# Score pass of a graph network: edge positions and lengths brought to all partitions by DMA instead of TensorE products

## The chip, the cores and the metric

The kernel runs on one core of one Trainium2 chip. The metric is the device time of one execution in microseconds (us), the median of the runs shown. Engines: PE is TensorE, DVE is VectorE, ACT is ScalarE, POOL is GpSimd, SP is SyncE; PEld is TensorE's loading of weights.

## What is computed

Four layers of a graph network over 6250 nodes of 128 values and 106250 edges. The change lies in the first layer, an attention with eight heads of 16 values:

```python
q = (x @ Wq.T + bq).reshape(n, H, HD)
k = (x @ Wk.T + bk).reshape(n, H, HD)
v = (x @ Wv.T + bv).reshape(n, H, HD)
attn = jnp.einsum('ehd,ehd->eh', q[row], k[col]) / math.sqrt(HD)
edge_bias = jax.nn.silu(edge_length @ We1.T + be1) @ We2.T + be2
attn = attn + edge_bias
cut = 0.5 * (jnp.cos(edge_length * math.pi / CUTOFF) + 1.0)
cut = cut * (edge_length < CUTOFF).astype(jnp.float32)
attn = attn * cut
attn_exp = jnp.exp(attn - jnp.max(attn, axis=0, keepdims=True))
```

An edge's score is the product of a row of `q` (at one end) with a row of `k` (at the other), plus a bias that comes from the edge's length alone. After this layer come two attention layers and two graph convolutions, which the change doesn't touch.

## The kernel before

**Order of work.** Edges are sorted by one end (a counting sort, stage `load_src`), so that 128 edges in a row, a tile, belong to few neighbouring nodes. There are R = 126 groups of G = 7 tiles, W = 896 edges in a group, and SLOTS = 3 groups are in work at a time. Every later stage (a second sort, two attentions, two convolutions) also runs over tiles of 128 edges, and each fetches one row per edge with an indirect DMA that POOL issues, one for each tile.

**Ahead of the score pass** stands `rows_by_group` (lines 910 to 983): the sorted edges are loaded as 126 rows of 896, DVE makes keys, positions `rel` (an edge's node less the first node of its tile) and run borders, and SP writes `rel_rows` to memory. Then `rows_to_columns` (985 to 1016) turns three of these rows into columns on PE, and ACT copies the products out at L1007: `other`, `rel`, `rel_bf` and `weight` (the length).

**The score pass** is `edge_scores` (1057 to 1326), one program for each engine, with semaphores between them. `pipelined` (97) calls on each engine prepare(group + 1), finish(group), and the sort steps `place` of another order beside them. For one group:

- POOL (L1139) gathers the seven tiles' rows of `k` and `v` (1 KB an edge) into one of three slots of `rows`. Ahead of the first it waits until that slot's last group was multiplied (`consumed`) and spilled (`spill_done`).
- ACT `columns_and_windows` (1099) copies the group's seven columns of positions and lengths into a slot (L1102, L1104) and issues seven loads of a window of 128 rows of `q` (L1110). `hidden_layer` (1112) makes the silu of all lengths (L1118) from the bank `ps_len`.
- PE `spread_columns` (1178): seven products with the identity lay the positions of each tile on all partitions (L1183, into `ps_rel`), seven more the lengths (L1190, into `ps_len`). `expand_windows` (1194): seven products of one-hot and window (L1200) give each edge its row of `q` in `ps_x`, and seven (L1206) give the biases. It waits until the group before was multiplied, as `ps_x` is there once:

```python
pe.wait_ge(hot_ready, gi + 2)
pe.wait_ge(win_loaded[s], (16 * G) * (i + 1))
pe.wait_ge(consumed, gi + SLOTS)
```

- DVE `one_hot` (1234) compares `ps_rel` with the partition's number (L1237), `score` (1240) multiplies and sums (L1249, L1251, L1255) and hands out the next indices (L1245). `place` (1258) is a part of the second sort, one group in three groups' time; its L1268 is a comparison of the same kind and size, with its input in SBUF as bf16.
- SP `three_groups` (1153) spills each gathered group's values to memory (L1157), reports a spill that has landed (`spill_done`), and loads two rows for `place` on all partitions once in three groups (L1164, L1166).

The banks of PSUM are taken by `ps_rel`, `ps_x` and `ps_len` (two each), `ps_place` and `ps_bias`.

Of the kernel before, what the change touches and what calls it, by code (L numbers as in the profile page):

```python
# [17 lines left out]
P = 128  # L18
N = 6250
E = 106250  # L20
D = 128
# [115 lines left out]
class Order:  # L137


    def __init__(self, nc, name, keep, edges, by_tile):  # L140
# [4 lines left out]
        self.rel_rows = nc.dram_tensor(f"rel_rows_{name}", [R, 8, P], BF16).ap()  # L145
# [5 lines left out]
        self.weight = sb("weight", [P, T])  # L151
        if by_tile:
            self.rel_flat = nc.dram_tensor(f"rel_flat_{name}", [R, W], BF16).ap()
            self.flags = nc.dram_tensor(f"flags_{name}", [T, 4, P], F32).ap()
        else:
            self.rel_bf = sb("rel_bf", [P, T], BF16)
            self.start = sb("start", [R, W])
            self.end = sb("end", [R, W])
            self.has_start = sb("has_start", [1, R])
            self.has_end = sb("has_end", [1, R])  # L160
# [755 lines left out]
def rows_by_group(nc, c, o):  # L916

    with stage(nc, f"rows_{o.name}") as st:
# [5 lines left out]
        rel_ones = st.sb("rel_ones", [R, 8, P], BF16)  # L924
        loaded, steps, based, based2, turned, tail_ready = (
            st.sem(n) for n in ("loaded", "steps", "based", "based2", "turned", "tail_ready"))
        edge_keys = o.payload.rearrange("(r w) f -> r w f", w=W)
        ps_flag = st.ps("flag", [P, 2, P])
        with nc.Block() as block:
            @block.sync  # L930
            def _(sp):
# [3 lines left out]
                with nc.allow_non_contiguous_dma(reason="one key per row"):  # L935
# [7 lines left out]
                sp.wait_ge(steps, 8)  # L943
                sp.dma_start(o.rel_rows.rearrange("r g e -> r (g e)"),
                             rel_ones[:].rearrange("r g e -> r (g e)")).then_inc(based2, 16)
                sp.wait_ge(based2, 48)

            @block.vector
            def _(dve):
# [4 lines left out]
                link(dve.memset(rel_ones[:], 1.0))  # L954
# [9 lines left out]
                link(dve.tensor_copy(rel_ones[:, 0:G, :], rel[:].rearrange("r (g e) -> r g e", e=P)))  # L964
# [10 lines left out]
            @block.tensor  # L975
            def _(pe):
                pe.wait_ge(steps, 14)
# [79 lines left out]
def edge_scores(nc, c, o, name, table, table_w, window, window_w, spill, spill_at, scores, heads, mode, k, early, counts):  # L1057


    with stage(nc, name) as st:  # L1060
        idx = st.sb("idx", [P, SLOTS, G], I32)
        rel = st.sb("rel", [P, SLOTS, G], BF16)
# [5 lines left out]
        ps_rel, ps_x = st.ps("rel", [P, 8, P]), st.ps("x", [P, 8, P])  # L1068
# [8 lines left out]
        (idx_staged, rel_staged, spread, hot_ready, expanded, consumed, reduced, scored, spill_done, pool_go, multiplied,  # L1077
         leaked) = (
            st.sem(n) for n in ("idx_staged", "rel_staged", "spread", "hot_ready", "expanded", "consumed", "reduced",
                                "scored", "spill_done", "pool_go", "multiplied", "leaked"))  # L1080
        gathered, win_loaded, spilled = ([st.sem(f"{n}{s}") for s in range(SLOTS)]
                                         for n in ("gathered", "win_loaded", "spilled"))
        bias_mode = mode == "dot"
        if bias_mode:
            length = st.sb("length", [P, SLOTS, G])
# [7 lines left out]
            ps_len, ps_bias = st.ps("len", [P, 8, P]), st.ps("bias", [P, G, H0])  # L1093
            len_staged, len_spread, hid_ready, biased = (
                st.sem(n) for n in ("len_staged", "len_spread", "hid_ready", "biased"))
        with nc.Block() as block:
            @block.scalar
            def _(act):
                def columns_and_windows(i, s):
# [27 lines left out]
                pipelined(act, R // SLOTS, SLOTS, columns_and_windows, hidden_layer)  # L1127
# [17 lines left out]
            def _(sp):  # L1145
# [24 lines left out]

                with sp.Fori(0, EG - 1) as i:
# [5 lines left out]
            def _(pe):  # L1177
                def spread_columns(i, s):
                    gi = SLOTS * i + s
                    pe.wait_ge(rel_staged, gi + 1)  # L1180
                    pe.wait_ge(hot_ready, gi + 1)
                    for j in range(G):
                        mm = pe.matmul(ps_rel[:, j, :], rel[:, s, j:j + 1].to_broadcast([P, P]), c.ident_bf[:],  # L1183
                                       start=True, stop=True)
                    mm.then_inc(spread, 1)
                    if bias_mode:
                        pe.wait_ge(len_staged, gi + 1)
                        pe.wait_ge(hid_ready, gi + 1)
                        for j in range(G):
                            mm = pe.matmul(ps_len[:, j, :], length[:, s, j:j + 1].to_broadcast([P, P]), c.ident[:],  # L1190
                                           start=True, stop=True)
                        mm.then_inc(len_spread, 1)

                def expand_windows(i, s):
# [35 lines left out]
                pipelined(pe, R // SLOTS, SLOTS, spread_columns, expand_windows, place)  # L1230

            @block.vector
            def _(dve):
                def one_hot(i, s):
                    gi = SLOTS * i + s
                    dve.wait_ge(spread, gi + 1)
                    dve.tensor_scalar(hot_t[:, s], ps_rel[:, 0:G, :], c.lane[:, 0:1], None,  # L1237
                                      ALU.is_equal).then_inc(hot_ready, 1)

                def score(i, s):  # L1240
# [6 lines left out]
                    if mode == "dot":  # L1247

                        dve.tensor_tensor(prod[:], ps_x[:, 0:G, :], rows[:, s, :, 0:D], ALU.mult).then_inc(consumed, 1)  # L1249
# [77 lines left out]


def weighted_sum(nc, c, o, name, acc, alpha, heads, spill=None, table=None):


    with stage(nc, name) as st:
        rows = st.sb("rows", [P, SLOTS, G, D])
        hot, msg = st.sb("hot", [P, SLOTS, G, P]), st.sb("msg", [P, SLOTS, G, D])
        idx = st.sb("idx", [P, SLOTS, G], I32)
        ps_sum = st.ps("sum", [P, SLOTS, 8, P])


        per_slot = lambda n: [st.sem(f"{n}{s}") for s in range(SLOTS)]
        loaded, ready, hot_ready, summed = (per_slot(n) for n in ("loaded", "ready", "hot_ready", "summed"))  # L1340
        pool_go, joined = st.sem("pool_go"), st.sem("joined")

        parts = [acc, st.sb("odd", [P, NP])]
        added = [[st.sem(f"added{s}_{j}") for j in range(G)] for s in range(SLOTS)]
        last_of = [(G - 1) // 2 * 2, (G - 2) // 2 * 2 + 1]
# [1510 lines left out]
```

## Time and profile before

| | |
|---|---|
| median of 3 runs | 8640.08 us (8637.33 to 8642.98) |
| profiled execution, its span | 11206.2 us |
| busy: PE, DVE, POOL, ACT | 5773.8, 5220.5, 6057.7, 2132.6 us |
| score pass in the profiled execution | gathers from 1799.77 us to about 3305 us |
| bytes moved by DMA | 797.39 MB |

The profiled execution took 1.297 times the median, so its stretches are longer than those of the runs that are timed. Durations of single instructions and their distances are read from it. A window's row gives its length, each engine's busy time with the count of instructions, the TensorE clock that was granted (1 is 2.4 GHz, 0.5 is 1.2 GHz), the busy share of the 16 DMA engines and GB/s. In a timeline, a piece has its start, its length, engine, line, what it does, and the idle time ahead of it with what ended it.

### The profile page before, as it was taken

The page shows a single profiled execution, that of the slowest core. Times are in us where ns is not written, and L with a number is a line of the kernel's source. Part 1 is how long each engine was busy: PE and PEld are TensorE (multiplying, and loading weights), DVE is VectorE, ACT ScalarE, POOL GpSimd, SP SyncE. Part 2 cuts the span into 40 slices and gives each one's busy share as a digit, 9 for nine tenths or more (in the row PEclk, how much of TensorE's full clock was granted, in tenths as well). Part 3 has the DMA queues.
Part 4 walks back from the last instruction along what each step waited for, and adds up shares of the span by engine and source line. Part 5 has one row for each costly group of instructions (what it writes and reads, how often), then busy time and mean ns, then how long its engine had stood idle before and what let it go on. Part 6 is the DMA issues. An engine that isn't in the chain of part 4 may idle for free. (4 is left out here: it accounts for less than half of the span.)

```text
span 11206.2 us, 124019 instructions
## 1 busy us (share of the span) xinstructions
PE 5773.8 (52%) x32444; PEld 5100.8 (46%) x32444; DVE 5220.5 (47%) x16881; ACT 2132.6 (19%) x4701; POOL 6057.7 (54%) x6231
## 2 busy tenths in 40 slices
PE   6555555777761266652555554365663333333333
PEld 5444444776661255542554544355552333333333
DVE  7545554444454266662555555244444333333334
ACT  1111111111111255541333344111111000000000
POOL 2555554555557544444444442555552666656664
PEclk8555556777775566666777776555555556565556
DMA  1000003565541133333333333233321222221111
GB/s 32 9 9 8 9 3 107 173 176 172 171 141 31 47 101 103 106 86 95 91 94 89 95 92 45 56 64 64 65 60 31 46 46 47 47 50 46 46 46 46
DMA packets 994448, 797.39 MB, mean 71 GB/s; under 512 B 425298, under 2 KB 867712, under 8 KB 993760
## 3 DMA queue, kind: packets, MB, share of 16 engines
q1 hardware_dynamic: 538308, 378.36, 13.0%
q0 software_dynamic: 211104, 354.07, 12.8%
q10 hardware_dynamic: 244600, 60.13, 2.4%
q8 instruction: 153, 2.51, 0.1%
q14 instruction: 283, 2.32, 0.1%
HBM read 696.34 MB, written 95.58 MB: 71 GB/s over the span
## 5 line engine op out<-in xcount | busy, mean ns | idle before, releaser
L1677 PE MATMUL conv_ps_sum<-conv_hot,conv_rows 128*128 128x128 f32 x3528 | 755.0, 390 | 1605.1 <-DVE conv_hot L1611 1002.8
L1677 PEld LDWEIGHTS conv_ps_sum<-conv_hot,conv_rows 128*128 128x128 f32 x3528 | 691.6, 293 | 1666.9 <-DVE conv_hot L1611 1080.3
L582 POOL DMA_INDIRECT payload_src<-load_src_pay,load_src_at_i x879 | 897.3, 1021 | 855.9 <-DVE load_src_at_i L546 601.9
L1795 POOL DMA_INDIRECT attend_rows<-xl_table,dst_other x879 | 829.8, 944 | 891.8 <-DVE attend_msg L2027 609.2
L1139 POOL DMA_INDIRECT scores_rows<-kv_table,scores_idx x882 | 843.7, 957 | 701.1 <-DVE scores_prod L1249 313.2
L1795 POOL DMA_INDIRECT attend_rows<-h_table,dst_other x879 | 830.1, 944 | 633.6 <-PE attend_ps_sum L1872 243.1
L1582 POOL DMA_INDIRECT conv_rows<-x_table,dst_other x879 | 836.8, 952 | 603.5 <-issue 247.8
L1582 POOL DMA_INDIRECT conv_rows<-conv_table,dst_other x879 | 837.1, 952 | 467.6 <-issue 247.5
L1624 DVE TENSOR_TENSOR acc<-acc,conv_ps_sum 128x128 f32 x1008 | 291.2, 289 | 1695.0 <-DMA attend_rows<-h_table,dst_other 822.6
L1855 PE MATMUL attend_ps_x<-attend_win,attend_hot_t 128*128 128x136 f32 (+1 forms) x3528 | 759.6, 322 | 421.1 <-issue 210.9
L713 POOL DMA_INDIRECT payload_dst<-place_dst_pay,place_dst_at_i x585 | 569.4, 973 | 577.5 <-DVE place_dst_at_i L857 394.1
L1855 PEld LDWEIGHTS attend_ps_x<-attend_win,attend_hot_t 128*128 128x128 f32 x3528 | 677.0, 264 | 427.0 <-issue 408.0
L1872 PE MATMUL attend_ps_sum<-attend_hot,attend_rows 128*128 128x128 f32 x1764 | 412.4, 424 | 438.9 <-DVE acc L2047 329.9
L2047 DVE TENSOR_TENSOR acc<-acc,attend_ps_sum 128x128 f32 x1764 | 504.2, 286 | 258.6 <-remote 92.2
L1872 PEld LDWEIGHTS attend_ps_sum<-attend_hot,attend_rows 128*128 128x128 f32 x1764 | 378.3, 324 | 522.4 <-issue 521.7
L1872 PE MATMUL attend_ps_sum<-attend_hot,attend_msg 128*128 128x128 f32 x1764 | 339.6, 358 | 522.0 <-DVE acc L2047 465.2
L1872 PEld LDWEIGHTS attend_ps_sum<-attend_hot,attend_msg 128*128 128x128 f32 x1764 | 301.4, 260 | 567.7 <-issue 532.0
L1190 PE MATMUL scores_ps_len<-const_ident,scores_length 128*128 128x128 f32 x1764 | 396.5, 413 | 289.3 <-ACT scores_hidden L1118 169.7
L1992 DVE SCALAR_TENSOR_TENSOR attend_mix<-attend_ps_x,att_wide 128x408 f32<-128x408 f32 x378 | 181.4, 484 | 740.6 <-DMA spill<-scores_rows 582.3
L1941 ACT ACTIVATE attend_hot_t<-attend_rel_all,const_minus_lane 128x896 f32<-128x896 bf16 x252 | 261.6, 1038 | 1321.8 <-DMA spill<-scores_rows 965.1
L1190 PEld LDWEIGHTS scores_ps_len<-const_ident,scores_length 128*128 128x128 f32 x1764 | 368.3, 316 | 307.9 <-issue 307.9
L771 PE MATMUL place_dst_ps_look<-place_dst_tab,place_dst_lo_t 128*128 128x50 f32 x1176 | 247.9, 394 | 457.5 <-issue 319.0
(469 smaller groups left out, 14765.2 us busy)
## 6 DMA issues: line engine op xcount, KB each, us to landing
attend_win<-xr_table SPq DMA_DIRECT2D x882, 68.0 KB
scores_win<-q_table ACTq DMA_DIRECT2D x882, 64.0 KB
spill<-scores_rows SPq DMA_DIRECT2D x126, 448.0 KB
place_dst_rows<-spill SPq DMA_DIRECT2D x126, 448.0 KB
attend_rel_all<-rel_flat_dst SPq DMA_DIRECT2D x252, 224.0 KB
place_dst_key_all<-key_rows_dst SPq DMA_DIRECT2D x84, 448.0 KB
x_nodes<-early_keys SPq DMA_DIRECT2D x42, 448.0 KB
place_dst_low_all<-low_rows_dst SPq DMA_DIRECT2D x84, 224.0 KB
```

What stands on the lines that cost most here:

```text
L582: pool.indirect_dma_start(o.payload, bass.IndirectOffsetOnAxis(ap=at_i[:, t:t + 1].bitcast(U32), axis=0), pay[:, t, :], None).then_inc(sca ...
L713: pool.indirect_dma_start(o.payload, bass.IndirectOffsetOnAxis(ap=at_i[:, t:t + 1].bitcast(U32), axis=0), pay[:, t, :], None).then_inc(sca ...
L1139: pool.indirect_dma_start(rows[:, s, j, :], None, table, bass.IndirectOffsetOnAxis(ap=idx[:, s, j:j + 1].bitcast(U32), axis=0)).then_inc(g ...
L1190: mm = pe.matmul(ps_len[:, j, :], length[:, s, j:j + 1].to_broadcast([P, P]), c.ident[:], start=True, stop=True)
L1582: pool.indirect_dma_start(rows[:, g % deep, t % G, :], None, table, bass.IndirectOffsetOnAxis(ap=o.other[:, t:t + 1].bitcast(U32), axis=0) ...
L1624: dve.tensor_tensor(at, at, ps_sum[:, n, j, :], ALU.add).then_inc(added, 1)
L1677: mm = pe.matmul(ps_sum[:, g % near, j, :], rows[:, g % deep, j, :], hot[:, g % near, j, :], start=True, stop=True)
L1795: pool.indirect_dma_start(rows[:, g % RING, t % G, :], None, table, bass.IndirectOffsetOnAxis(ap=o.other[:, t:t + 1].bitcast(U32), axis=0) ...
L1855: mm = pe.matmul(ps_x[:, bank, at:at + window_w], hot_t[:, g % 2, j, :], win[:, g % 3, j, :], start=True, stop=not two_sided)
L1872: mm = pe.matmul(ps_sum[:, j, :], what, hot[:, g % 2, j, :], start=True, stop=True)
L1941: act.activation(out, rel_all[:, g % 2, :].rearrange("p (j e) -> p j e", e=P), ACT.Square, bias=c.minus_lane[:, 0:1]).then_inc(squared_t, 1)
L2047: dve.tensor_tensor(at, at, ps_sum[:, j, :], ALU.add).then_inc(added, 1)
```

## The change

`rows_by_group` writes two flat tables to memory, the positions of each group as bf16 and the lengths as float32, in place of `rel_rows`; `rows_to_columns` turns two rows instead of three and makes two column tables instead of four. In `edge_scores` SP loads a group's row of each table onto all 128 partitions, two groups ahead, and DVE's comparison and ACT's silu read these. PE's `spread_columns` is gone with ACT's two copies. The four banks that come free give `ps_x` three sets, one a slot, so that `expand_windows` waits for the group three before. A function that nothing calls (`weighted_sum`) is deleted too.

```diff
-        self.rel_rows = nc.dram_tensor(f"rel_rows_{name}", [R, 8, P], BF16).ap()
-        self.weight = sb("weight", [P, T])
+        self.rel_flat = nc.dram_tensor(f"rel_flat_{name}", [R, W], BF16).ap()
...
-            self.rel_bf = sb("rel_bf", [P, T], BF16)
+            self.length_flat = nc.dram_tensor(f"length_flat_{name}", [R, W], F32).ap()
...
-                sp.wait_ge(steps, 8)
-                sp.dma_start(o.rel_rows.rearrange("r g e -> r (g e)"),
-                             rel_ones[:].rearrange("r g e -> r (g e)")).then_inc(based2, 16)
-                sp.wait_ge(based2, 48)
+                sp.wait_ge(flats_ready, 2)
+                sp.dma_start(o.length_flat, o.length[:]).then_inc(flat_out, 16)
+                sp.dma_start(o.rel_flat, rel_bf[:]).then_inc(flat_out, 16)
+                sp.wait_ge(flat_out, 32)
...
-                link(dve.memset(rel_ones[:], 1.0))
...
-                link(dve.tensor_copy(rel_ones[:, 0:G, :], rel[:].rearrange("r (g e) -> r g e", e=P)))
+                dve.tensor_copy(rel_bf[:], rel[:]).then_inc(flats_ready, 1)
+                dve.tensor_copy(o.length[:], rows[:, :, 2]).then_inc(flats_ready, 1)
...
-            (rows[:, :, 1], [o.other[:, 0:T]]), (rel[:], [o.rel[:], o.rel_bf[:]]), (rows[:, :, 2], [o.weight[:]])],
-            [(o.real[:], rows[:, :, 3]), (o.length[:], rows[:, :, 2])])
+            (rows[:, :, 1], [o.other[:, 0:T]]), (rel[:], [o.rel[:]])],
+            [(o.real[:], rows[:, :, 3])])
...
-        rel = st.sb("rel", [P, SLOTS, G], BF16)
+        rel_all = k["spare"][:, 4 * W:4 * W + SLOTS * W // 2].bitcast(BF16).rearrange("p (s w) -> p s w", s=SLOTS)
+        length_all = st.sb("length_all", [P, SLOTS, W])
...
-        ps_rel, ps_x = st.ps("rel", [P, 8, P]), st.ps("x", [P, 8, P])
+        ps_x = st.ps("x", [P, SLOTS, 8, P])
...
-                    act.copy(rel[:, s], group(o.rel_bf, gi)).then_inc(rel_staged, 1)
-                    if bias_mode:
-                        act.copy(length[:, s], group(o.weight, gi)).then_inc(len_staged, 1)
...
-                        act.wait_ge(len_spread, gi + 1)
+                        act.wait_ge(length_in[s], 16 * (i + 1))
                         act.wait_ge(biased, gi + 1)
-                        act.activation(hidden[:], ps_len[:, 0:G, :], ACT.Silu, bias=k["be1"],
-                                       scale=k["we1"]).then_inc(hid_ready, 1)
+                        act.activation(hidden[:], length_all[:, s].rearrange("p (g e) -> p g e", e=P), ACT.Silu,
+                                       bias=k["be1"], scale=k["we1"]).then_inc(hid_ready, 1)
...
+                def rows_of_edges(i, s):
+                    at = bass.ds(SLOTS * i + s, 1)
+                    sp.dma_start(rel_all[:, s % SLOTS], o.rel_flat[at, :].to_broadcast([P, W])
+                                 ).then_inc(rel_in[s % SLOTS], 16)
+                    sp.dma_start(length_all[:, s % SLOTS], o.length_flat[at, :].to_broadcast([P, W])
+                                 ).then_inc(length_in[s % SLOTS], 16)
+
                 def three_groups(i, more):
                     for s in range(SLOTS):
                         gi = SLOTS * i + s
+                        if more or s + 2 < SLOTS:
+                            sp.wait_ge(hot_ready, gi + 1)
+                            sp.wait_ge(hid_ready, gi + 1)
+                            rows_of_edges(i, s + 2)
                         sp.wait_ge(gathered[s], (16 * G) * (i + 1))
...
+                rows_of_edges(0, 0)
+                rows_of_edges(0, 1)
...
-                def spread_columns(i, s):
...
+                def nothing(i, s):
+                    return
...
-                    pe.wait_ge(consumed, gi + SLOTS)
+                    pe.wait_ge(consumed, gi + 1)
                     for j in range(G):
-                        mm = pe.matmul(ps_x[:, j, 0:window_w], hot_t[:, s, j, :], win[:, s, j, :], start=True, stop=True)
+                        mm = pe.matmul(ps_x[:, s, j, 0:window_w], hot_t[:, s, j, :], win[:, s, j, :], start=True, stop=True)
...
-                    dve.wait_ge(spread, gi + 1)
-                    dve.tensor_scalar(hot_t[:, s], ps_rel[:, 0:G, :], c.lane[:, 0:1], None,
+                    dve.wait_ge(rel_in[s], 16 * (i + 1))
+                    dve.tensor_scalar(hot_t[:, s], rel_all[:, s].rearrange("p (g e) -> p g e", e=P), c.lane[:, 0:1], None,
                                       ALU.is_equal).then_inc(hot_ready, 1)
```

## Rows read from the trace of the kernel before

**Rows 1.** Windows: the score pass's gathers, and the sum of all seven such stretches.

```profile
1800.00:3305.00 1505.00, 1116.86 (x6959) 1035.59 (x6960) 702.78 (x1574) 165.77 (x379) 843.34 (x882) 0.71 0.59 173
...
sum 10327.00, PE 5284.99 PEld 4689.61 DVE 4590.20 ACT 1882.79 POOL 5972.01; mean PE 755.00 PEld 669.94 DVE 655.74 ACT 268.97 POOL 853.14
```

**Rows 2.** Timeline of POOL in the score pass: gathers one after another.

```profile
2516.81 0.94 POOL L1139 DMA_INDIRECT scores_rows<-kv_table,scores_idx  x1 [4.09 <-DVE scores_prod L1249]
2518.06 1.11 POOL L1139 DMA_INDIRECT scores_rows<-kv_table,scores_idx  x1 [0.30 <-issue]
2519.48 0.95 POOL L1139 DMA_INDIRECT scores_rows<-kv_table,scores_idx  x1 [0.30 <-issue]
```

**Rows 3.** Timeline 2506 to 2517 us, all engines: two engines wait for PE's report.

```profile
2508.87 1.63 PE L1206 MATMUL scores_ps_bias<-we2t,scores_hidden 128*128 128x8 f32 x14
...
2514.75 1.10 ACT L1118 ACTIVATE scores_hidden<-scores_ps_len,be,we 128x896 f32<-128x896 f32 x1 [10.87 <-remote]
2514.84 0.17 DVE L1245 COPY scores_idx<-src_other 128x7 int32 x1 [7.03 <-remote]
```

**Rows 4.** Window 1840 to 3300 us: PE, PEld, DVE, ACT, POOL busy, clock, DMA share, GB/s.

```profile
1840.00:3300.00 1460.00, 1099.17 (x6844) 1018.57 (x6843) 688.56 (x1554) 160.10 (x366) 817.97 (x856) 0.71 0.59 173
```

**Rows 5.** Groups by line, 1840 to 3300 us: busy us, mean ns, idle before, releasers.

```profile
L1139 POOL DMA_INDIRECT scores_rows<-kv_table,scores_idx x856 | 818.1, 956 | 642.3 <-DVE scores_prod L1249 301.2 <-issue 276.2 <-SPq L1161 57.3
L1190 PE MATMUL scores_ps_len<-const_ident,scores_length 128*128 128x128 f32 x1713 | 385.0, 413 | 271.1 <-ACT scores_hidden L1118 151.6 <-issue 119.3
L1183 PE MATMUL scores_ps_rel<-const_ident_bf,scores_rel 128*128 128x128 bf16 x854 | 96.2, 263 | 20.1 <-issue 20.1
L1237 DVE TENSOR_SCALAR scores_hot_t<-scores_ps_rel,const_lane 128x896 f32<-128x896 f32 x123 | 141.0, 1147 | 54.6 <-remote 41.5 <-issue 7.5 <-PE scores_ps_rel L1183 0.2
L1268 DVE TENSOR_SCALAR x_nodes<-x_nodes,const_lane 128x896 f32<-128x896 bf16 x41 | 27.7, 676 | 0.0
L1104 ACT COPY scores_length<-src_weight 128x7 f32 (+1 forms) x122 | 23.8, 195 | 0.0
```

**Rows 6.** Timeline of ACT: the last two copies of the turn ahead of the pass.

```profile
1792.20 3.61 ACT L1007 CAST src_rel_bf<-turn_src_ps_turn 128x882 bf16<-128x882 f32 x1
1795.38 2.00 ACT L1007 COPY src_weight<-turn_src_ps_turn 128x882 f32<-128x882 f32 x1
```

**Rows 7.** Timeline of DVE in the turn: the copy that moves into the stage ahead.

```profile
1788.20 0.99 DVE L1015 COPY length_row<-rows_src_rows 126x896 f32<-126x896 f32 x1
```

**Rows 8.** Timeline of DVE: comparisons and products of numbers that lie in SBUF.

```profile
1803.74 0.63 DVE L1308 TENSOR_SCALAR acc<-acc 126x896 f32<-126x896 f32 x1
...
1805.64 0.63 DVE L1311 TENSOR_SCALAR acc<-length_row 126x896 f32<-126x896 f32 x1
...
2518.38 0.68 DVE L1268 TENSOR_SCALAR x_nodes<-x_nodes,const_lane 128x896 f32<-128x896 bf16 x1
2518.97 1.14 DVE L1237 TENSOR_SCALAR scores_hot_t<-scores_ps_rel,const_lane 128x896 f32<-128x896 f32 x1
```

**Rows 9.** Timeline of POOL in the pass's first us.

```profile
1803.83 1.35 POOL L1139 DMA_INDIRECT scores_rows<-kv_table,scores_idx  x1 [0.30 <-issue]
1805.48 0.95 POOL L1139 DMA_INDIRECT scores_rows<-kv_table,scores_idx  x1 [0.30 <-issue]
```

**Rows 10.** DMA issues: out and in, count, KB of one.

```profile
x_nodes<-early_keys SPq DMA_DIRECT2D x42, 448.0 KB
...
x_nodes<-early_lows SPq DMA_DIRECT2D x42, 224.0 KB
```

**Rows 11.** Windows of the pass in which the DMA engines moved most.

```profile
2293.00:2296.00 3.00, 3.00 (x31) 3.00 (x31) 2.81 (x6) 1.28 (x3) 0.78 (x1) 0.97 1.13 340
...
2290.50:2295.50 5.00, 5.00 (x39) 5.00 (x38) 4.09 (x7) 1.15 (x3) 0.28 (x1) 0.81 1.03 308
2290.75:2299.50 8.75, 8.75 (x62) 8.75 (x62) 6.85 (x12) 1.28 (x3) 3.37 (x4) 0.71 0.93 275
```

**Rows 12.** Timeline of SP: the issue of two rows for all partitions.

```profile
2532.30 0.34 SPq L1164 DMA_DIRECT2D x_nodes<-early_keys  x1
2534.10 0.71 SPq L1166 DMA_DIRECT2D x_nodes<-early_lows  x1
```

More of the change, by code:

```diff
@@ L923, in rows_by_group @@
         flag = st.sb("flag", [R, 2])
-        rel_ones = st.sb("rel_ones", [R, 8, P], BF16)
-        loaded, steps, based, based2, turned, tail_ready = (
-            st.sem(n) for n in ("loaded", "steps", "based", "based2", "turned", "tail_ready"))
+        rel_bf = st.sb("rel_bf", [R, W], BF16)
+        loaded, steps, based, based2, turned, tail_ready, flat_out, flats_ready = (
+            st.sem(n) for n in ("loaded", "steps", "based", "based2", "turned", "tail_ready", "flat_out", "flats_ready"))
         edge_keys = o.payload.rearrange("(r w) f -> r w f", w=W)
@@ L976, in _ @@
             def _(pe):
-                pe.wait_ge(steps, 14)
+                pe.wait_ge(steps, 12)
                 pe.transpose(ps_flag[0:1, 0, 0:R], flag[:, 0:1], c.ident[0:R, 0:R])
@@ L1076, in edge_scores @@
         columns_made, rows_free = st.sem("columns_made"), st.sem("rows_free")
[L1077 to L1082, printed above, removed]
+        idx_staged, hot_ready, expanded, consumed, reduced, scored, spill_done, pool_go = (
+            st.sem(n) for n in ("idx_staged", "hot_ready", "expanded", "consumed", "reduced", "scored", "spill_done",
+                                "pool_go"))
+        gathered, win_loaded, spilled, rel_in, length_in = (
+            [st.sem(f"{n}{s}") for s in range(SLOTS)]
+            for n in ("gathered", "win_loaded", "spilled", "rel_in", "length_in"))
         bias_mode = mode == "dot"
         if bias_mode:
-            length = st.sb("length", [P, SLOTS, G])
             hidden, warm = st.sb("hidden", [P, G, P]), st.sb("warm", [P, 1])
@@ L1092, in edge_scores @@
             cut_steps, turn_ready, sined = st.sem("cut_steps"), st.sem("turn_ready"), st.sem("sined")
-            ps_len, ps_bias = st.ps("len", [P, 8, P]), st.ps("bias", [P, G, H0])
-            len_staged, len_spread, hid_ready, biased = (
-                st.sem(n) for n in ("len_staged", "len_spread", "hid_ready", "biased"))
+            ps_bias = st.ps("bias", [P, G, H0])
+            hid_ready, biased = st.sem("hid_ready"), st.sem("biased")
         with nc.Block() as block:
@@ L1098, in _, with windows @@
             def _(act):
-                def columns_and_windows(i, s):
+                def windows(i, s):
                     gi = SLOTS * i + s
                     act.wait_ge(consumed, gi + 1)
-                    act.copy(rel[:, s], group(o.rel_bf, gi)).then_inc(rel_staged, 1)
-                    if bias_mode:
-                        act.copy(length[:, s], group(o.weight, gi)).then_inc(len_staged, 1)
                     _, base = nc.values_load_multi_w_load_instructions(
@@ L1126, in _ @@
                     act.sem_inc(hid_ready, 1)
-                pipelined(act, R // SLOTS, SLOTS, columns_and_windows, hidden_layer)
+                pipelined(act, R // SLOTS, SLOTS, windows, hidden_layer)
             @block.gpsimd
@@ L1177, in _ @@
             def _(pe):
-                def spread_columns(i, s):
[L1179 to L1192, printed above, removed]
+                def nothing(i, s):
+                    return
                 def expand_windows(i, s):
@@ L1229, in _ @@
                     pe.sem_inc(biased, 1)
-                pipelined(pe, R // SLOTS, SLOTS, spread_columns, expand_windows, place)
+                pipelined(pe, R // SLOTS, SLOTS, nothing, expand_windows, place)
             @block.vector
@@ L1247, in score @@
                     if mode == "dot":
-                        dve.tensor_tensor(prod[:], ps_x[:, 0:G, :], rows[:, s, :, 0:D], ALU.mult).then_inc(consumed, 1)
+                        dve.tensor_tensor(prod[:], ps_x[:, s, 0:G, :], rows[:, s, :, 0:D], ALU.mult).then_inc(consumed, 1)
                         dve.wait_ge(consumed, gi + (SLOTS + 1))
```

147 lines of the change are left out of this document (2 added, 145 removed).

## The prediction, made before the change was run

> **What bounds the kernel now.** I read the windows first, then POOL's timeline, then the score pass by line, its DMA windows last. The thing to see is that the profiled execution can't be taken at its own length. Its span, 11206.2 us, is its whole time, 1.297 times the median of the runs. Seven stretches in which POOL fetches or scatters rows hold 10327.0 us of it, the score pass about 1505 [rows 1]; 879.2 us lie between them. These stretches issue 6 x 879 + 882 = 6156 indirect DMAs (879 tiles hold edges, the pass runs 882). If the gaps between stretches last as long in a timed run, 8640.1 - 879.2 = 7760.9 us are left for them, 1.261 us each. The timeline shows what one costs where nothing holds POOL up: 2516.81 to 2518.06, 1.25 us from start to start, of which 0.95 are work [rows 2]. 6156 x 1.25 = 7695 us, so only some 66 us of a timed run are unexplained by POOL's issue, in all seven stretches together.
>
> So the longer waits of the profile are largely its own. In the pass the biases' products end at 2510.50, yet ACT and DVE, which wait for products of PE, both start at about 2514.8 after 10.87 and 7.03 us of idleness [rows 3]: the report came some 4 us after the last product shown. Over 1840 to 3300 us, 122 groups at 11.97 us each, PE is busy 9.01 us a group, DVE 5.64, ACT 1.31 [rows 4]; POOL spends 642.3 us idle, 301.2 of it until DVE's product [rows 5]. In a timed run I take the pass to be POOL's: 7 x 1.25 = 8.75 us a group.
>
> **The change part by part.** The pass's work is repeated 126 times, and only what POOL feels counts.
>
> Ahead of the pass: two of ACT's four copies go. The second of the kept ones hands over at 1792.20, the last ends at 1797.38, and POOL's first gather follows that end: -5.2 us [rows 6]. The copy of lengths moves from the turn, where ACT's chain covered it, into DVE's chain of the stage ahead: +1.0 us [rows 7]. The memory writes of the two flat tables take the place of one write there and run beside DVE's chain; without that cover they would cost a transfer of a few us once. Sum: -4.2 us.
>
> PE loses L1190's 385.0 and L1183's 96.2 us [rows 5], 3.94 of 9.01 us a group; what is left, 5.07 us at a mean granted clock of 0.71, would be 7.2 us if all ran at 0.5, still under 8.75. ACT loses two copies of about 0.19 us a group. Three sets of `ps_x` let the expansion run ahead of DVE's product. All this is worth at most the unexplained 66 us if it all lay in this pass, and nothing if none does (a loss is excluded, since only work and a wait go). By its share of the gathers the pass holds 66 x 882 / 6156 = 9.5 us; about 7 of these are existing collisions of the kind below (42 x 0.17) and stay. I take -2.3.
>
> The comparison `one_hot` now reads bf16 from SBUF. DVE has the same one in `place`: L1268 takes 676 ns where L1237 takes 1147 from PSUM [rows 5], so DVE saves 0.47 us a group, hidden. But POOL's gathers beside such instructions are longer: the one that starts at 2518.06, with L1268 at 2518.38, takes 1.11 us and the next comes 1.42 us after it, 0.17 late [rows 2, 8]; L1308 goes with one of 1.35 us, 0.40 late, and L1311 with one of 0.95, not late [rows 8, 9]. The gather beside L1237, at 2519.48, stays at 0.95 [rows 2, 8]. The change makes 126 more such comparisons, and POOL has no slack to hide them: 126 x 0.17 = +21.7 us, between 0 and 126 x 0.40 = +50. I take 0.17, as that is the row of this form.
>
> The Trainium skill, SBUF — State Buffer, section Who interferes with whom, states the rule: a DVE instruction in a two-port mode, a comparison with a scalar among them, locks GpSimd out of their shared ports for the whole instruction. The trace agrees in kind, but with 0.17 to 0.40 us late in two of three cases, not the whole 0.63 to 0.68. By the rule the sum would be about 8719 (the fourth rival).
>
> DMA: a group moves 173 GB/s x 11.97 us = 2.07 MB now [rows 4]; two rows for all partitions, 224 and 448 KB as the like ones of `place` [rows 10], make it 2.76 MB. To fit POOL's 8.75 + 0.17 = 8.92 us a group, the 16 engines must hold 309 GB/s. The trace never asks that for long: its best 3 us moved 340 GB/s, its best 5 us 308, one of 8.75 us 275, with POOL idle for most of it [rows 11]. So the added bytes cost between nothing (at 340: 8.1 us a group) and 126 x (10.04 - 8.92) = +141 us (at 275). I take nothing: in the 275 window the engines were not fed all the time.
>
> SP: two more issues a group, 0.34 and 0.71 us by the like ones [rows 12], and two waits, for a comparison and a silu of the group before. Behind them stand the spill and the report of the spill that POOL's gathers need. Comparison and silu of that group come ahead of its score, which is about due when SP arrives; the next gather to be spilled lands a period later, so some 1.1 us are hidden in 8.9. If that cover failed, at most 126 x 1.1 = 132 us, which I give to the second rival.
>
> Sum: -4.2 - 2.3 + 21.7 = +15.2 us, 8655 us. Its own range goes from 8634 (no collision) to 8690 (0.40 each).
>
> **The rivals.** First, PE's chain is the bound of the pass after all. For it: 9.01 us of PE work a group against 8.75, and 271.1 us of idle time ahead of L1190, most of it until the silu [rows 5], a circle that the change opens. Against: the even 1.261 us a gather, and the late reports. If 45 to all of the 66 us stand here, the time is 8640 - 4 - 66 + 22 = 8592 to about 8613; 8595 if the collisions weigh less. It would lie lower still if the gaps are shorter in a timed run.
>
> Second, slower: the DMA engines become the bound. Its place is POOL's wait for landed rows and spills, and it decides from 309 GB/s down. The pass's share and rate, 173 / 0.59, give 293 GB/s [rows 4], 9.42 us a group, 126 x (9.42 - 8.92) = +63 us on the forecast: 8718; at 275 GB/s 8796. For it: every window of a period's length moved less than is needed [rows 11]. Against: the shares over 1 show that packets overlap. The Trainium skill, DMA: Bandwidth & Descriptors, section Issuing engines are not separate DMA queues, states the mechanism: SP's transfers and GpSimd's run on the same 16 engines and interleave.
>
> Third, nothing that the change does reaches POOL: collisions fall where POOL waits anyway. Then 8640 - 4 = 8636.
>
> Fourth, every comparison holds POOL up for its whole length, as L1308 nearly did with 0.40 of its 0.63 us [rows 8, 9]: 126 x 0.676 = 85 us, 8719. Against it stand L1268's 0.17 and L1311's nothing.
>
> Fifth, the rows come too late and DVE waits for them in the comparison. Two groups ahead is some 17 us, and 0.69 MB at 293 GB/s take 2.3, so I give it almost nothing.
>
> **How the numbers follow.** A measurement tells about 0.2% from no change, 17 us. Forecast 0.38, the rivals 0.25, 0.16, 0.14, 0.05 and 0.02. The forecast's range reaches from no change to +50: 0.20 same, 0.18 slower. The first rival gives 0.21 faster, 0.04 same; the second 0.16 slower; the third 0.02 faster, 0.12 same; the fourth and fifth 0.07 slower. Faster 0.23, same 0.36, slower 0.41. Cases of both signs hold the chance, so the range for 8 in 10 reaches from 8585 (past the first rival's 8592) to 8755 (half way between the second's 8718 and 8796); the likeliest case's own is 8634 to 8690.
>
> **What would show it.** In the changed trace: the turn shorter by ACT's two copies, about 5 us to POOL's first gather; L1190 and L1183 gone; the comparison near 0.68 us; gathers beside it 0.17 us longer, so that their mean rises from 956 ns towards 956 + 170 / 7 = 980; DMA GB/s up by a third at the same pace. POOL waiting for spills or landed rows would speak for the second rival. The prediction is wrong if the time falls by more than 17 us (the pass was not POOL's) or rises by over 50 (DMA or SP).

## The result and the profile after

| | before | after |
|---|---|---|
| median of 20 runs | 8642.65 us (8635.30 to 8648.66) | 8652.65 us (8641.65 to 8660.16) |
| ratio to before | | 1.0013, 95% interval 1.0007 to 1.0019 |
| profiled execution, its span | 11206.2 us | 8648.5 us |

The change costs about 10 us, less than the 0.2% that the prediction took for a measurement's resolution, though the interval lies above 1. This time the profiled execution was not lengthened, so that whole stretches can be read. Busy time by engine, from the page of the changed kernel:

```profile
PE 5367.4 (62%) x29791; PEld 4774.3 (55%) x29791; DVE 5164.8 (60%) x16880; ACT 2091.4 (24%) x4447; POOL 6065.6 (70%) x6231
```

The rows of before that the prediction rests on come from a lengthened execution. The kernel before was therefore profiled again (the first experiment), and that execution had a span of 8640.8 us. The two are compared first by their windows over 1380 to 2470 us, inside both passes (length, busy us of PE, PEld, DVE, ACT, POOL with counts, granted clock, DMA share, GB/s). The changed kernel:

```profile
1380.00:2470.00 1090.00, 858.97 (x4259) 785.98 (x4258) 630.80 (x1540) 137.14 (x121) 829.86 (x848) 0.61 1.01 306
```

The kernel before, second profile; [rows 4] is the same view of the lengthened one:

```profile
1380.00:2470.00 1090.00, 950.49 (x6979) 875.27 (x6979) 701.07 (x1579) 171.49 (x371) 827.61 (x862) 0.84 0.82 234
```

PE, DVE and ACT all lost work, and DMA moves 306 GB/s in place of 234. POOL is as busy as it was, yet it got 848 gathers done in place of 862. The whole pass by POOL's line says by how much (count, busy us, mean ns, idle us before them and its releasers; the first gather's wait for the stage ahead is the 34.7 or 39.2 within it; `issue` stands for a wait for nothing that the profile shows). After:

```profile
L1135 POOL DMA_INDIRECT scores_rows<-kv_table,scores_idx x882 | 864.2, 980 | 305.1 <-issue 252.7 <-DVE scores_idx L1292 34.7 <-DVE scores_prod L1245 8.8
```

Before, second profile:

```profile
L1139 POOL DMA_INDIRECT scores_rows<-kv_table,scores_idx x882 | 848.2, 962 | 307.7 <-issue 257.5 <-DVE scores_idx L1296 39.2 <-DVE scores_prod L1249 8.5
```

The pass, from its first gather to its end, took 864.2 + 305.1 - 34.7 = 1134.6 us against 848.2 + 307.7 - 39.2 = 1116.7. Of the 17.9 us, 16.0 are longer gathers (980 against 962 ns) and 1.9 idle time between them. The wait ahead of the pass is 4.5 us shorter. That leaves +13.4 us; between the two spans there are +7.7, the rest of the program having taken 5.7 us less in this execution, which is within the spread of the runs.

What POOL waited for from 1380 to 2470 us of the changed kernel (total us, times, longest):

```profile
POOL scores_rows L1135 <- issue: 242.7, 790, 1.5
POOL scores_rows L1135 <- DVE scores_prod L1245: 8.8, 29, 0.3
POOL scores_rows L1135 <- SPq L1168: 7.0, 23, 0.3
POOL scores_rows L1135 <- SPq L1176: 1.8, 6, 0.3
```

Waits of 0.3 us are the distance that POOL keeps between any two gathers, so the engines named beside them cost nothing. The groups by line of the same stretch show what answers to [rows 5]: L1190, L1183 and L1104 are gone, and the comparison is now L1233.

```profile
L1233 DVE TENSOR_SCALAR scores_hot_t<-acc,const_lane 128x896 f32<-128x896 bf16 x122 | 87.0, 713 | 15.4 <-issue 9.3
L1264 DVE TENSOR_SCALAR x_nodes<-x_nodes,const_lane 128x896 f32<-128x896 bf16 x40 | 27.3, 682 | 0.0
L1241 DVE COPY scores_idx<-src_other 128x7 int32 x121 | 23.9, 198 | 365.7 <-DMA scores_rows<-kv_table,scores_idx 361.2 <-PE scores_ps_x L1196 4.5
...
L1196 PE MATMUL scores_ps_x<-scores_win,scores_hot_t 128*128 128x128 f32 x1699 | 369.8, 403 | 6.6 <-DVE scores_hot_t L1233 6.0 <-DMA scores_win<-q_table 0.3 <-issue 0.2
```

DVE waits 361.2 us for gathered rows: it is POOL that everybody waits for. One collision in the timeline, POOL first, then DVE:

```profile
1764.05 0.95 POOL L1135 DMA_INDIRECT scores_rows<-kv_table,scores_idx  x1 [0.30 <-issue]
1765.30 1.22 POOL L1135 DMA_INDIRECT scores_rows<-kv_table,scores_idx  x1 [0.30 <-issue]
1766.82 0.95 POOL L1135 DMA_INDIRECT scores_rows<-kv_table,scores_idx  x1 [0.30 <-issue]
...
1765.01 0.69 DVE L1233 TENSOR_SCALAR scores_hot_t<-acc,const_lane 128x896 f32<-128x896 bf16 x1 [0.24 <-issue]
```

The comparison runs from 1765.01 to 1765.70; the gather that starts beside it takes 1.22 us, and the next one comes 0.27 us late.

### The profile page after: what moved, and what is told of

It reads as the page before. It is cut to its first block and busy times, and to the rows that moved or that the text cites. A ratio compares the mean times of both kernels' runs of the same rounds, so it can differ in the third digit from the quotient of the medians.

```text
span 8648.5 us, 118788 instructions
## 1 busy us (share of the span) xinstructions
PE 5367.4 (62%) x29791; PEld 4774.3 (55%) x29791; DVE 5164.8 (60%) x16880; ACT 2091.4 (24%) x4447; POOL 6065.6 (70%) x6231
## 5 line engine op out<-in xcount | busy, mean ns | idle before, releaser
L1507 PE MATMUL conv_ps_sum<-conv_hot,conv_rows 128*128 128x128 f32 x3528 | 827.6, 426 | 1242.3 <-issue 1174.5
L1507 PEld LDWEIGHTS conv_ps_sum<-conv_hot,conv_rows 128*128 128x128 f32 x3528 | 763.2, 327 | 1305.7 <-issue 1246.1
L582 POOL DMA_INDIRECT payload_src<-load_src_pay,load_src_at_i x879 | 869.0, 989 | 439.3 <-issue 285.5
L1135 POOL DMA_INDIRECT scores_rows<-kv_table,scores_idx x882 | 864.2, 980 | 305.1 <-issue 252.7
L460 PE MATMUL load_src_ps_look<-load_src_running,load_src_one_lo_t 128*128 128x50 f32 x1764 | 438.2, 351 | 0.0
L1688 PE MATMUL attend_ps_x<-attend_rows,const_ident 128*128 128x136 f32 x1764 | 411.5, 321 | 0.0
L1202 PE MATMUL scores_ps_bias<-we2t,scores_hidden 128*128 128x8 f32 x1764 | 310.5, 312 | 154.5 <-DVE scores L1251 154.2
L1202 PEld LDWEIGHTS scores_ps_bias<-we2t,scores_hidden 128*128 128x128 f32 x1764 | 309.0, 270 | 171.7 <-issue 170.9
L1196 PE MATMUL scores_ps_x<-scores_win,scores_hot_t 128*128 128x128 f32 x1764 | 383.5, 403 | 23.9 <-DMA scores_win<-q_table 17.6
```

What stands on the lines that cost most here:

```text
L460: pe.matmul(ps_look[:, j, 0:HB], one_lo_t[:, s, j, :], running[:, k, :], start=True, stop=True).then_inc(looked, 1)
L582: pool.indirect_dma_start(o.payload, bass.IndirectOffsetOnAxis(ap=at_i[:, t:t + 1].bitcast(U32), axis=0), pay[:, t, :], None).then_inc(sca ...
L1135: pool.indirect_dma_start(rows[:, s, j, :], None, table, bass.IndirectOffsetOnAxis(ap=idx[:, s, j:j + 1].bitcast(U32), axis=0)).then_inc(g ...
L1202: mm = pe.matmul(ps_bias[:, j, :], hidden[:, j, :], k["we2t"], start=True, stop=True)
L1507: mm = pe.matmul(ps_sum[:, g % near, j, :], rows[:, g % deep, j, :], hot[:, g % near, j, :], start=True, stop=True)
```

## The experiments

The pass is worked out for each as above (busy + idle - the wait ahead of its first gather). Ratios are to the kernel before on the same chip: its median was 8642.65 us beside "after", 8654.92 beside the next three rows and 8643.58 beside the last four. A pass comes from one profiled execution of each kernel, so differences of a few us between passes have no interval.

| kernel | gathers' mean, ns | busy, us | idle, us | pass, us | ratio (95% interval) |
|---|---|---|---|---|---|
| before, second profile | 962 | 848.2 | 268.5 | 1116.7 | one run |
| after | 980 | 864.2 | 270.4 | 1134.6 | 1.0013 (1.0007 to 1.0019) |
| two tensors | 1012 | 892.8 | 269.7 | 1162.5 | 1.0045 (1.0031 to 1.0059) |
| comparison twice | 984 | 867.6 | 270.8 | 1138.4 | 1.0021 (1.0012 to 1.0030) |
| rows loaded once | 974 | 858.8 | 268.6 | 1127.4 | 1.0008 (0.9999 to 1.0017) |
| lane in PSUM | 962 | 848.6 | 272.7 | 1121.3 | 1.0001 (0.9992 to 1.0010) |
| one set of banks | 978 | 862.8 | 269.5 | 1132.3 | 1.0011 (1.0002 to 1.0020) |
| before, rows added | 964 | 850.0 | 271.3 | 1121.3 | 1.0008 (0.9999 to 1.0017) |
| all in PSUM | 946 | 834.2 | 269.9 | 1104.1 | 0.9988 (0.9978 to 0.9997) |

**The kernel before once more.** No edit.

> The kernel before, unchanged, for a second look at its score pass in a profile that may not be lengthened. Collision theory: if this execution has its usual length, the 882 gathers of the pass take about 956 ns each and follow one another at about 1.26 us, so that the pass takes some 1112 us against 1134.6 us after the change; POOL waits for no product of PE or DVE. Rival (PE's chain bounded the pass before, and what it gave back was spent by the change elsewhere): POOL's idle time in the pass is mostly until DVE's product, 40 us or more of it, and the pass takes 1130 us or longer.

Measured: span 8640.8 us, a pass of 1116.7 us (some 5 more than expected), gathers of 962 ns. POOL's waits in 1380 to 2470 us, and two of PE's lines:

```profile
POOL scores_rows L1139 <- issue: 251.7, 826, 0.3
POOL scores_rows L1139 <- DVE scores_prod L1249: 8.5, 28, 0.3
POOL scores_rows L1139 <- SPq L1161: 1.8, 6, 0.3
...
L1190 PE MATMUL scores_ps_len<-const_ident,scores_length 128*128 128x128 f32 x1736 | 306.8, 347 | 76.1 <-ACT scores_hidden L1118 75.3 <-issue 0.6
L1200 PE MATMUL scores_ps_x<-scores_win,scores_hot_t 128*128 128x128 f32 x1757 | 251.1, 301 | 46.9 <-DVE scores_prod L1249 46.6
```

No wait is longer than 0.3 us, where [rows 2] shows one of 4.09 and [rows 5] 301.2 us for DVE's product. PE was not the bound before, and the long waits belonged to that profile.

**Two tensors.**

```diff
-    dve.tensor_scalar(hot_t[:, s], rel_all[:, s].rearrange(...), c.lane[:, 0:1], None, ALU.is_equal)
+    dve.tensor_tensor(hot_t[:, s].rearrange("p g e -> p (g e)"), rel_all[:, s],
+                      c.lane[:, 0:1].to_broadcast([P, W]), ALU.is_equal)
```

> The changed kernel, with the comparison of the pass written with two tensors (the lane numbers are broadcast along the row as the second one) in place of a tensor and a scalar. Collision theory: the gathers beside it are not held up any more, their mean in the pass goes from 979 back to about 955 ns, the pass is some 22 us shorter (126 x 0.17), the time about 8630 us, 0.9987 of the kernel before; the comparison itself gets longer than 713 ns, which nobody feels. Rival (DMA engines or the transfers of the rows cost the time): the gathers' spacing stays, the time stays at about 8652 us, 1.001 of before.

Both theories missed: the kernel got slower. The whole pass by POOL's line, and the comparison from 1380 to 2470 us:

```profile
L1135 POOL DMA_INDIRECT scores_rows<-kv_table,scores_idx x882 | 892.8, 1012 | 304.8 <-issue 252.1 <-DVE scores_idx L1292 35.1 <-SPq L1168 9.7
...
L1233 DVE TENSOR_TENSOR scores_hot_t<-acc,const_lane 128x896 f32<-128x896 bf16 x119 | 129.8, 1090 | 14.9 <-issue 9.4
```

The comparison still held POOL up, and for longer; it takes 1090 ns in place of 713. The 27.9 us that the pass gained over "after" come from the comparison and not from DMA, since this edit changes nothing else; but "a tensor and a scalar" was not what made it collide. The new form still has both operands in SBUF.

The Trainium skill, SBUF — State Buffer, section Who interferes with whom, names this case: a DVE instruction with two SBUF inputs contends with a GpSimd instruction that reads SBUF, and one with at most one such input outside the two-port modes does not. The traces agree with both halves (next, "lane in PSUM"). The section also infers that a two-tensor instruction leaves the generation of descriptors alone; the 1012 ns here speak against that.

**Lane in PSUM.** One operand moves out of SBUF; the edit is shown against "two tensors". The free bank comes from giving up two of the three sets of `ps_x`.

```diff
+    ps_held = st.ps("held", [P, 2, 512])
+    held(dve.tensor_copy(ps_held[:, 1, 511:512], c.lane[:, 0:1]))
...
-                      c.lane[:, 0:1].to_broadcast([P, W]), ALU.is_equal)
+                      ps_held[:, 1, 511:512].to_broadcast([P, W]), ALU.is_equal)
```

> The changed kernel, with the lane numbers of the pass's comparison read from a column in PSUM, so that the comparison has one operand in SBUF and a second in PSUM, as the product has (for the free bank, one set of banks for the windows as before the change). Refined theory (the two-tensor form cost more because both its operands lay in SBUF; a comparison with one operand in SBUF that runs at one element a cycle leaves POOL's gathers alone, as the one from PSUM did): gathers beside this comparison alone take 946 ns again in place of 1046, their mean in the pass falls from 979 to 961 to 967 ns, the pass from 1134.6 to 1117 to 1124 us, the time to 0.9992 to 1.0000 of the kernel before. Rival (any write of bf16 rows into f32 by DVE holds POOL up, wherever the second operand lies): the gathers beside it stay above 1040 ns, the time at 1.001 to 1.0045.

Measured: 1121.3 us, 962 ns, 1.0001. The same two views:

```profile
L1137 POOL DMA_INDIRECT scores_rows<-kv_table,scores_idx x882 | 848.6, 962 | 307.6 <-issue 256.6 <-DVE scores_idx L1294 34.9 <-DVE scores_prod L1247 6.7
...
L1235 DVE TENSOR_TENSOR scores_hot_t<-acc,scores_ps_held 128x896 f32<-128x896 bf16 x123 | 133.4, 1084 | 16.2 <-issue 9.5 <-DMA acc<-rel_flat_src 1.0
```

The comparison is as long as with two tensors (1084 ns), and its collisions are gone: POOL's busy time is that of before within 0.4 us. The refined theory holds, the rival falls; the time lies at the edge of what was expected. From "two tensors" to here only the operand's place and the sets of banks have changed, and the next run shows that the banks give nothing. Whether the comparison with a scalar collides because both its operands lie in SBUF or because its form is the faster one (713 against 1084 ns) was not tested apart.

**One set of banks**, the control for the last one.

```diff
-    ps_x = st.ps("x", [P, SLOTS, 8, P])
+    ps_x = st.ps("x", [P, 8, P])
...
-    pe.wait_ge(consumed, gi + 1)
+    pe.wait_ge(consumed, gi + SLOTS)
```

> The changed kernel with one set of banks for the windows in place of three. Theory (POOL's gathers set the pass, PE and DVE have time left): no change, the pass at 1134.6 us within 3, the time at 1.0013 of the kernel before within 0.001. Rival (the three sets gave back part of what the collisions cost): the pass 5 us or more longer, 1.002 or more.

Measured: 1132.3 us, 1.0011.

```profile
L1135 POOL DMA_INDIRECT scores_rows<-kv_table,scores_idx x882 | 862.8, 978 | 304.4 <-issue 253.0 <-DVE scores_idx L1292 34.9 <-DVE scores_prod L1245 7.0
```

The three sets give nothing. Against this control the comparison with its lane in PSUM takes 1132.3 - 1121.3 = 11.0 us out of the pass, and the medians of the timed runs are 8.4 us apart (8652.35 and 8643.96).

**Rows loaded once.** SP's two transfers a group are left out after the third group.

```diff
-    act.wait_ge(length_in[s], 16 * (i + 1))
+    act.wait_ge(length_in[s], 16)
...
-    rows_of_edges(i, s + 2)
...
+    rows_of_edges(0, 2)
...
-    dve.wait_ge(rel_in[s], 16 * (i + 1))
+    dve.wait_ge(rel_in[s], 16)
```

> The changed kernel, with positions and lengths brought to all partitions for the first three groups alone, so that the other groups compute with those of the first three (the scores are not the reference's); the comparison and the silu run as before. Collision theory: DMA and SP cost nothing, the time stays at about 8652 us (within 5), the gathers' mean at 979 ns, DMA in the pass falls from 306 to some 230 GB/s. Rival (the added 0.69 MB a group or SP's two issues cost the time): the pass gets 15 us or more shorter, 8637 us or less.

```profile
L1135 POOL DMA_INDIRECT scores_rows<-kv_table,scores_idx x882 | 858.8, 974 | 303.5 <-issue 264.7 <-DVE scores_idx L1292 34.9 <-DVE scores_prod L1245 3.4
...
1380.00:2470.00 1090.00, 821.94 (x4318) 755.56 (x4316) 633.78 (x1556) 140.03 (x124) 829.89 (x853) 0.63 0.81 232
```

DMA falls to 232 GB/s and the pass by 7.2 us: between the two theories. Idle time is back at that of before (268.6 us), and 10.6 of the 16.0 us of longer gathers stay, with no row on its way.

**The kernel before, rows added**: the transfers alone, into one place for each table that nothing reads, each after the one before has landed. The positions come from `rel_rows`; for the lengths, which have no flat table here, rows of the sort's keys of the same size are loaded.

```diff
+    sp.wait_ge(hot_ready, gi + 1)
+    sp.wait_ge(hid_ready, gi + 1)
+    sp.wait_ge(rel_in, 16 * (gi + 2))
+    sp.wait_ge(length_in, 16 * (gi + 2))
+    rows_of_edges(i, s + 2)
```

> The kernel before, with the two transfers of rows to all partitions added, 0.69 MB a group from SyncE under the same waits, into columns that nothing reads; the comparison still reads PSUM. If the transfers cost time by themselves (as the 7 us between the changed kernel and the one that loads rows once suggest): the pass goes from 1116.7 to about 1123 us, gathers' mean from 961 to about 966 ns, the time to 1.0008 of the kernel before. If they cost only together with the comparison in SBUF (by moving it against the gathers): the pass stays at 1117 within 2, the time at 1.0000.

```profile
L1142 POOL DMA_INDIRECT scores_rows<-kv_table,scores_idx x882 | 850.0, 964 | 311.0 <-issue 251.3 <-DVE scores_idx L1316 39.7 <-DVE scores_prod L1269 8.5
...
1380.00:2470.00 1090.00, 945.99 (x6938) 875.53 (x6936) 691.11 (x1560) 170.46 (x370) 825.68 (x858) 0.84 1.00 311
```

The pass is 4.6 us longer, 2.8 of it idle time. In all the kernels that load the rows POOL's idle time is 1.0 to 4.2 us above that of before, and 0.1 where they are loaded once. The timed runs leave it open, as their interval holds 1.000. The traces say more: neither in the kernel before nor with the rows loaded once is a wait between two gathers longer than 0.33 us, and each of the seven kernels that load the rows has four to six of 0.34 to 2.05 us. So the transfers probably cost a few us by themselves. What these longer waits end on was not found out.

**Comparison twice**, both times into the same tile, the second after the first has ended.

> The changed kernel, with the comparison of the pass made twice into the same tile. Collision theory: each further comparison costs what the first does, 126 x 0.17 = 22 us, so about 8674 us, 1.0038 of the kernel before, and the gathers' mean in the pass goes to about 1003 ns; if each instruction held POOL up for its whole 0.713 us, +90 us. Rival (the DMA engines or the rows' transfers cost the time): DVE's idle time takes it up, about 8652 us, 1.001.

Measured: 1138.4 us, 984 ns, 1.0021: 3.8 us more than after where 22 were expected of the collision theory, 0 of the rival, and 90 if POOL stood still for a whole instruction. The two lines from 1380 to 2470 us:

```profile
L1234 DVE TENSOR_SCALAR scores_hot_t<-acc,const_lane 128x896 f32<-128x896 bf16 x121 | 87.2, 721 | 15.5 <-issue 9.4 <-DMA acc<-rel_flat_src 0.3
L1237 DVE TENSOR_SCALAR scores_hot_t<-acc,const_lane 128x896 f32<-128x896 bf16 x122 | 83.7, 686 | 4.4
```

So the price is not one for each instruction. For the changed kernel I sorted the 84 comparisons of the pass that have no comparison of `place` beside the same two gathers by their start, counted from the start of the gather that was running. The delay is what this gather and the next took above 946 ns:

```
start after the gather's, us   count   delay, mean us   comparison, mean us
0.00 to 0.15                     9        0.00             0.686
0.15 to 0.30                     3        0.10             0.688
0.30 to 0.45                    17        0.24             0.686
0.45 to 0.60                    15        0.05             0.860
0.60 to 0.75                     6        0.01             0.736
0.75 to 0.90                    11        0.11             0.686
0.90 to 1.05                     6        0.28             0.687
1.05 to 1.20                    11        0.34             0.695
1.20 and later                   5        0.26             0.688
all                             84        0.162
```

The price depends on the moment: nothing at a gather's start, up to 0.46 us at some moments around the next one's start, and from 0.45 to 0.75 us it is mostly DVE that is held up. In the kernel with the comparison made twice, 59 of the second ones start 0.15 to 0.30 us after a gather, where the mean delay was 0.05 us. This fits the little that the second costs; it is read from the trace, and no run moved a comparison alone.

Taken one by one, the delays end with the comparison. In the changed kernel 49 of them are above 0.04 us. For 19, of comparisons that start 0.26 to 0.44 us after a gather, the comparison's end less the delay lies 0.82 to 0.84 us after the start of that gather; for 26, that start at 0.75 to 1.15, it lies at 1.37 to 1.39 us, shortly after the next gather has begun. So a gather seems to stand still at one of two moments until the comparison is over, and runs on beside it otherwise. With two tensors only the later moment shows (53 of 57 delays, at 1.36 to 1.38 us), and a comparison of 1.09 us ends later: single delays go up to 0.92 us.

With the lane in PSUM the 85 such comparisons delay a gather by 0.003 us on the mean.

**All in PSUM.** As "lane in PSUM", and the comparisons and the ranking of `place` (L1257, L1260, L1264, L1269 of after) read one operand from PSUM too. Three short copies and a sum of 128x7 (L1289 of after) stay in SBUF, so that the expectation says a little more than the edit does.

```diff
+    held(dve.tensor_copy(ps_held[:, 0, 0:EG * G], early.lo[:, 0:EG * G]))
+    held(dve.tensor_copy(ps_held[:, 1, 0:EG * G], early.hi[:, 0:EG * G]))
+    held(dve.tensor_copy(ps_held[:, 0, 384:512], c.before[:]))
...
-    dve.tensor_tensor(early.lo1, early.column_g, per_tile(group(early.lo, i), P), ALU.is_equal)
+    dve.tensor_tensor(early.lo1, early.column_g, per_tile(group(ps_held[:, 0], i), P), ALU.is_equal)
...
```

> As the one with the lane numbers in PSUM, and the three comparisons of the placing and the ranking read one operand from PSUM too, so that no DVE instruction of the pass has two operands in SBUF or runs faster than one element a cycle. Refined theory: nothing holds the gathers up, their mean goes to 946 to 950 ns and the pass to 1103 to 1110 us (882 x 1.2504 = 1103), the time to 0.998 to 0.999 of the kernel before, faster than both kernels. Rival: DVE, with longer comparisons, becomes late and POOL waits for its product; the pass stays at 1117 us or more, the time at 1.000 or more.

```profile
L1137 POOL DMA_INDIRECT scores_rows<-kv_table,scores_idx x882 | 834.2, 946 | 305.1 <-issue 250.4 <-DVE scores_idx L1294 35.2 <-DVE scores_prod L1247 10.7
...
L1235 DVE TENSOR_TENSOR scores_hot_t<-acc,scores_ps_held 128x896 f32<-128x896 bf16 x124 | 134.5, 1085 | 15.8 <-issue 9.4 <-DMA acc<-rel_flat_src 0.6
...
L1266 DVE TENSOR_TENSOR x_nodes<-x_nodes,scores_ps_held 128x896 f32<-128x896 bf16 x42 | 45.4, 1082 | 0.0
...
1380.00:2470.00 1090.00, 885.59 (x4362) 812.02 (x4361) 733.09 (x1591) 140.53 (x124) 815.49 (x863) 0.59 1.01 312
```

DVE is busier by 102 us in this window than in the changed kernel (733.09 against 630.80), and the kernel is the fastest of all: 0.9988 of before. Gathers take 946 ns throughout, the pass 1104.1 us, near POOL's own 882 x 1.25.

## Why the prediction was near

The forecast of 8655 us stood 2 us from the median, and its main mechanism was the one that decides. That it came so close is partly luck: it was 15.2 us on top of 8640.08, and what was measured is 10.0 us on top of 8642.65, the median of more runs. Not every term had its size, and one step of the working did not hold.

- **POOL bounds the pass, at 1.25 us a gather**: right. The second profile of before gives 1116.7 / 882 = 1.266 us on the mean.
- **The even 1.261 us, and 66 us unexplained in all seven stretches**: this step failed. It let the gaps between the stretches last 879.2 us in a timed run too. In the second profile the seven stretches take 7904.1 of the 8640.8 us and the gaps 736.7, so that an indirect DMA takes 1.284 us on the mean and 209 us stand above 6156 x 1.25, most of them in the two sorts (stretches of 1156.5 and 1216.0 us). That 1.261 lies next to the pass's own 1.266 is luck.
- **The turn, -4.2 us**: -4.5 measured in POOL's wait. ACT's last two copies are gone. In the changed kernel's timeline of ACT and of POOL (compare [rows 6]):

```profile
1345.91 1.77 ACT L1007 COPY src_rel<-turn_src_ps_turn 128x882 f32<-128x882 f32 x1
1348.95 1.28 ACT L1119 ACT_TABLE_LOAD   x1 [1.27 <-PEq L82]
...
1350.08 0.97 POOL L1135 DMA_INDIRECT scores_rows<-kv_table,scores_idx  x1 [34.74 <-DVE scores_idx L1292]
```

- **-2.3 us of unexplained time in the pass**: not there. The second profile of before and the one of after show no wait that went. The pass held 14.2 us above 882 x 1.25, not 9.5, and the existing collisions, taken as about 7 us, were 848.2 - 834.2 = 14.0 us, as their removal in "all in PSUM" showed.
- **Collisions, +21.7 us**: the term of the sum that was mis-sized. It measured +16.0 us of longer gathers, 0.127 us for each of 126, and 862.8 - 848.6 = 14.2 us between "one set of banks" and "lane in PSUM", which both load the rows. The single price was near: 0.162 us by the table where the comparison stands alone, against the 0.17 of one row. A third of them fall beside comparisons of `place` and add less. The forecast mean of 980 ns came out, but the step was from 962 and not from 956: luck again.
- **DMA, nothing**: nearly. The rows cost 1.9 us of idle time in the changed kernel, and 4.6 us alone; and with them the comparisons collided for 16.0 us instead of 10.6, because they start at other moments: with the rows loaded once 40 of the 83 that stand alone start 0.15 to 0.30 us after a gather, where a delay is 0.08 us on the mean. The engines held 306 GB/s over the whole pass at a share of 1.01, and 312 where POOL was faster. The second rival's 293 GB/s was no limit.
- **SP**: hidden. Its issues took 0.33 and 0.58 us as medians of 126 (up to 1.52), and no report of a spill came late by more than POOL's own 0.3 us in the waits:

```profile
1711.45 0.33 SPq L1151 DMA_DIRECT2D acc<-rel_flat_src  x1
1711.96 0.33 SPq L1153 DMA_DIRECT2D scores_length_all<-length_flat_src  x1
...
1715.70 0.50 SPq L1151 DMA_DIRECT2D acc<-rel_flat_src  x1
1716.38 0.50 SPq L1153 DMA_DIRECT2D scores_length_all<-length_flat_src  x1
```

- **The first rival** (PE's chain) falls with the second profile of before. **The third** (nothing reaches POOL) falls with the lane in PSUM, which takes 11.0 us out of the pass. **The fourth** (the whole 0.676 us each): the mean is 0.16.

By the Trainium skill, SBUF — State Buffer, section Who interferes with whom, whichever of the two starts second is blocked until the first has ended. The traces agree in that either engine can be the one that waits and that a gather's delay ends with the comparison. They differ in that a gather does not keep DVE out for its whole length: the nine comparisons that began in a gather's first 0.15 us took 0.686 us as ever, and the most that one of them cost a gather was 0.46 of its 0.69 us.

## What to carry to other kernels

Where GpSimd's indirect DMAs set the pace, as here, work that is freed on other engines is worth nothing, and a cheaper DVE instruction can cost more than the dear one it replaces: look at where its operands lie, and leave one of them in PSUM, even if it then takes 1.08 us in place of 0.71. When a profiled execution is much longer than the timed runs, take from it durations and distances of single instructions, and set the length of a stretch by the timed runs. The stages of sorting in this kernel have comparisons of the same kinds beside POOL (`load_src` above all, with a mean gather of 989 ns); a remedy there was not tried.

## What the runs showed of the hardware that was not expected

- A slower two-tensor comparison held the gathers up more than the fast one with a scalar: 892.8 against 864.2 us of POOL's time. With one operand in PSUM the same instruction of 1084 ns held nothing up (0.003 us a gather on the mean).
- Of the 49 delays of the changed kernel 45 are what was left of the comparison at one of two moments, 0.82 us after a gather's start or 0.12 to 0.14 us after the next one's (1.37 to 1.39 less 1.25).
- The engine that loses is not always POOL: comparisons that began 0.45 to 0.60 us after a gather took 0.860 us instead of 0.686.
- With the products gone, TensorE's granted clock in the pass fell from 0.84 to 0.61, between its levels of 1.2 and 2.4 GHz. What is left runs slower (L1200's 301 ns are L1196's 403), so that 39% fewer products (4259 against 6979) save only 10% of PE's busy time, 858.97 against 950.49 us. Here that cost nothing.
- The kernel before in two profiled executions: spans of 11206.2 and 8640.8 us, with POOL's long waits only in the first.
